# Paged attention on one core: keys stored turned and loaded page by page

### Which function is being tuned?

```python
q = rope(rmsnorm(x @ Wq.T)); k = rope(rmsnorm(x @ Wk.T)); v = x @ Wv.T
kc = k_cache[block_table].reshape(B, 512, 8, 128)      # 16 pages of 32 keys each
vc = v_cache[block_table].reshape(B, 512, 8, 128)
scores = einsum('bqhd,bkhd->bhqk', q, concat(kc, k)) * SCALE   # masked by length
o = einsum('bhqk,bkhd->bqhd', softmax(scores), concat(vc, v))
x = x + o @ Wo.T
x = x + layer1(x); x = x + layer2(x); x = x + layer3(x)
```

### What does the change do?

The cache of keys is laid out on the host as one block of 128 x 64 values (32 keys of each of two heads) for each group and page, already with the head dimension on the partitions. The kernel loads the 16 pages of a batch with 16 transfers of 32 KB, at addresses that the issuing engine reads from a table of pages: batches 0 and 1 of a round are issued by SyncE, 2 and 3 by ScalarE, in its steps 0 to 4. TensorE no longer turns keys, ScalarE no longer copies them out of PSUM, and GpSimd gathers values alone (1 KB a row instead of 2 KB). The score matmul reads the pages in place, with a stride. Some scratch memory that lay in the old buffers moves to the new ones.

```diff
+KEYS_AT = {0: (2, range(0, 8)), 1: (2, range(8, 16)), 2: (3, range(0, 6)), 3: (3, range(6, 12)), 4: (3, range(12, 16))}
...
-        kv = sb("kv", [P, BT, CH, 2 * GH * D])
-        kT = sb("kT", [P, 2, L])
+        kT = sb("kT", [P, BT, NPP, GH * PSIZE])
+        vv = sb("vv", [P, BT, CH, GH * D])
+        pages = sb("pages", [1, B * NPP], I32)
...
+            sp.dma_start(pages[:], t["pages"]).then_inc(s["pages_in"], 16)
+            sp.wait_ge(s["pages_in"], 16)
+
+            SP_B = 2
+
+            def load_keys(m, g, i, b, first=False):
+
+                if not first:
+                    sp.wait_ge(s["s_psum"], (m - 1) * PAIRS + GH * (b + 1))
+                    sp.sem_inc(s["sync_waits"], 1)
+                _, pgs = nc.values_load_multi_w_load_instructions(
+                    pages[:, bass.ds((i * BT + b) * NPP, NPP)], engines=[mybir.EngineType.SP], min_val=0, max_val=PAGES - 1,
+                    skip_runtime_bounds_check_because="the table holds pages of the cache")
+                for j, page in enumerate(pgs):
+                    sp.dma_start(kT[:, b, j, :], t["kT"][bass.ds(g * PAGES + page, 1)].rearrange("a p n -> (a p) n")
+                                 ).then_inc(s[f"kt_in{b}"], 16)
+
+            for b in range(2):
+                load_keys(0, 0, 0, b, True)
+            sp.wait_ge(s["w_lo_done"], 3 * HALVES)
+            for b in range(2, BT):
+                load_keys(0, 0, 0, b, True)
             sp.wait_ge(s["ropes_made"], 1)
             sp.dma_start(t["ropes"], ropes.rearrange("p t f d -> p (t f d)")).then_inc(s["ropes_out"], 16)
             sp.wait_ge(s["zeroed"], 2)
...
-            def load_round(m, i, store=True, load=True, landing=()):
+            def load_round(m, i, kg, ki, store=True, load=True, landing=()):
 
 
                 sp.wait_ge(s["x_lo_done"], m)
...
                 sp.dma_start(x_in[:], t["xT"][bass.ds(i, 1)].rearrange("a p k n -> p (a k) n")).then_inc(s["xt_in"], 16)
                 if store:
                     store_stream(m - 3, i + (TILES - 3))
+                for load_part, g, part in landing:
+                    load_part(g, part)
+                if kg is not None:
+                    load_keys(m - 1, kg, ki, 0)
                 if load:
                     load_stream(m - 2, i + (TILES - 2))
                 load_deltas(m - 1)
-                for load_part, g, part in landing:
-                    load_part(g, part)
-
+                for b in range(1, 2) if kg is not None else ():
+                    load_keys(m - 1, kg, ki, b)
                 sp.wait_ge(s["multiplied"], 3 * m)
                 sp.sem_inc(s["sync_waits"], 1)
                 sp.dma_start(rope[:].rearrange("p f d -> p (f d)"), t["ropes"][:, bass.ds(i * (4 * D), 4 * D)]).then_inc(s["rope_in"], 16)
+                for b in range(2, SP_B) if kg is not None else ():
+                    load_keys(m - 1, kg, ki, b)
                 load_values(m - 1)
...
-                        po.indirect_dma_start(out=kv[:, b, c, :], out_offset=None, in_=t["kv"],
+                        po.indirect_dma_start(out=vv[:, b, c, :], out_offset=None, in_=t["v"],
...
-            def keys(n, i):
-
-                act.wait_ge(s["kt_psum"], n * PAIRS + (i + 1))
-                nc.scalar.copy(kT[:, i % 2, :], bank(KT)).then_inc(s["kt_sb"], 1)
...
+            def pages_of(n, ki, b):
+                act.wait_ge(s["pages_in"], 16)
+                act.wait_ge(s["s_psum"], n * PAIRS)
+                act.sem_inc(s["act_waits"], 1)
+                return nc.values_load_multi_w_load_instructions(
+                    pages[:, bass.ds((ki * BT + b) * NPP, NPP)], engines=[mybir.EngineType.Activation], min_val=0, max_val=PAGES - 1,
+                    skip_runtime_bounds_check_because="the table holds pages of the cache")[1]
+
+            def load_keys(kg, b, j, page):
+                act.dma_start(kT[:, b, j, :], t["kT"][bass.ds(kg * PAGES + page, 1)].rearrange("a p n -> (a p) n")
+                              ).then_inc(s[f"kt_in{b}"], 16)
+
+            def round_(n, kg=None, ki=None, last=False, new=None, weights={}, output_weights={}):
                 for i in range(PAIRS + 2):
...
+                    if i in KEYS_AT and kg is not None:
+                        b, part = KEYS_AT[i]
+                        if part[0] == 0:
+                            pgs = pages_of(n, ki, b)
+                        for j in part:
+                            load_keys(kg, b, j, pgs[j])
...
-            def keys(n, i):
-
-                b, h = divmod(i, GH)
-                if h == 0:
-                    pe.wait_ge(s[f"kv_in{b}"], (n + 1) * (16 * CH))
-                pe.wait_ge(s["kt_sb"], n * PAIRS + i)
-                for c in range(CH):
-                    ins = nc.tensor.transpose(bank(KT)[:, P * c:P * (c + 1)], kv[:, b, c, D * h:D * (h + 1)], ident[:])
-                ins.then_inc(s["kt_psum"], 1)
...
-                    if i + 1 < PAIRS:
-                        keys(n, i + 1)
                     if i < PAIRS:
                         b, h = divmod(i, GH)
                         if i == 0:
                             pe.wait_ge(s["kn_sb"], n + 1)
                             pe.wait_ge(s["qt_sb_v"], n + 1)
-                        pe.wait_ge(s["kt_sb"], n * PAIRS + (i + 1))
+                        if h == 0:
+                            pe.wait_ge(s[f"kt_in{b}"], (n + 1) * (16 * NPP))
                         pe.wait_ge(s["s_done"], n * PAIRS + i)
-                        mm(bank(SC), qT[:, h, b, :], kT[:, i % 2, :], start=True, stop=True)
+                        mm(bank(SC).rearrange("p (j k) -> p j k", j=NPP), qT[:, h, b, :], kT[:, b, :, PSIZE * h:PSIZE * (h + 1)],
+                           start=True, stop=True)
...
-        "kv": np.concatenate([cache(L0_cond_k_cache), cache(L0_cond_v_cache)], axis=2).reshape(GROUPS * PAGES * PSIZE, -1),
+        "v": cache(L0_cond_v_cache).reshape(GROUPS * PAGES * PSIZE, -1),
+        "kT": np.asarray(L0_cond_k_cache).reshape(PAGES, PSIZE, GROUPS, GH, D).transpose(2, 0, 4, 3, 1).reshape(GROUPS * PAGES, D, -1),
+        "pages": table.reshape(1, -1),
```

More of the change, by code:

```diff
@@ L139, in bank @@
             return psum[:, 512 * b:512 * b + n]
-        SC, PT, KT, O, MA, MB = 0, 2, 4, 5, 6, 7
+        SC, PT, O, MA, MB = 0, 2, 5, 6, 7
         names = """consts_in params_in big_in rows_ready tabs_in xt_in w_in w1_in w2_in wo_in vnew_in wq_loaded
             x_hi_done x_lo_done w_hi_done w_lo_done wo_hi_done wo_lo_done w_parts wo_parts ropes_made ropes_out rope_in stream_in acc_in acc_out x1_in ot_hi
-            pool_waits vector_waits sync_waits kv_in0 kv_in1 kv_in2 kv_in3 kv_used0 kv_used1 kv_used2 kv_used3 zeroed
-            rows_now_in0 rows_now_in1 rows_now_in2 rows_now_in3 mix_in rows_v angles
-            kt_psum kt_sb s_psum s_done p_sb pt_psum pt_sb pv_done o_sb ot_psum ot_sb
+            pool_waits vector_waits sync_waits act_waits kv_in0 kv_in1 kv_in2 kv_in3 kv_used0 kv_used1 kv_used2 kv_used3 zeroed
+            rows_now_in0 rows_now_in1 rows_now_in2 rows_now_in3 kt_in0 kt_in1 kt_in2 kt_in3 pages_in mix_in rows_v angles
+            s_psum s_done p_sb pt_psum pt_sb pv_done o_sb ot_psum ot_sb
             qt_psum qt_sb_a qt_sb_v kn_psum kn_sb proj_psum raw_a raw_v v_sb crossed multiplied
@@ L159, in build @@
         wo_stage = stage[:].rearrange("p (h n) -> p h n", h=QH // WO_PARTS)
-        w_stages = [w_stage, wq_in[:].bitcast(F32).rearrange("p (k n) -> p k n", k=KC), kv[:, 1]]
-        ropes = kv[:, BT // 2:BT].rearrange("p b c (f d) -> p (b c) f d", f=4)
-        x2T, x3, x3T, y = (kv[:, j] for j in range(4))
+        w_stages = [w_stage, wq_in[:].bitcast(F32).rearrange("p (k n) -> p k n", k=KC),
+                    kT[:, 2:4].rearrange("p b j n -> p (b j n)").rearrange("p (k n) -> p k n", k=KC)]
+        ropes = vv[:].rearrange("p b c n -> p (b c n)").rearrange("p (t f d) -> p t f d", t=TILES, f=4)
+        kT_tiles, vv_tiles = (b[:].rearrange(pat).rearrange("p (h t n) -> p h t n", h=2, t=WAVE)
+                              for b, pat in ((kT, "p b j n -> p (b j n)"), (vv, "p b c n -> p (b c n)")))
+        x2T, x3, x3T, y = kT_tiles[:, 0], kT_tiles[:, 1], vv_tiles[:, 0], vv_tiles[:, 1]
         x2T = x2T.rearrange("p t (k n) -> p t k n", k=KC)
@@ L186, in _ @@
             sp.dma_start(cols[:], t["c_cols"]).then_inc(s["params_in"], 16)
-            sp.dma_start(kT[:, 0, 0:B * CH].bitcast(I32), t["tbl_rep"]).then_inc(s["params_in"], 16)
+            sp.dma_start(pT[:, 0, 0:B * CH].bitcast(I32), t["tbl_rep"]).then_inc(s["params_in"], 16)
             sp.dma_start(small[:, 0, :].bitcast(I32), t["len_rep"]).then_inc(s["params_in"], 16)
@@ L283, in _ @@
             load_output_weights(0, 0)
-            load_round(1, 1, store=False, load=False)
+            load_round(1, 1, None, None, store=False, load=False)
             sp.wait_ge(s["stream_in"], 16)
             load_stream(0, 0, True)
```

(40 more changed lines are left out.)

### What does the profiler show before the change?

One profiled execution on the slowest core, in us unless ns is written; L12 is line 12 of the kernel. 1 busy time (PEld: TensorE's weight loads), 2 busy tenths in 40 slices (PEclk: granted clock), 3 DMA queues, 4 the chain that ended last, 5 costly groups with the idle time before them and its releaser, 6 DMA issues.

```text
span 1477.4 us, 27429 instructions
## 1 busy us (share of the span) xinstructions
PE 1401.6 (95%) x8626; PEld 1141.6 (77%) x8626; DVE 799.7 (54%) x1522; ACT 766.7 (52%) x1978; POOL 688.8 (47%) x721
## 2 busy tenths in 40 slices
PE   2799999999999999999999999999999999999798
PEld 1578888887878888887878887887887888888664
DVE  7665455556565554456565544556665455555322
ACT  2465555555565555455565554556665545555311
POOL 6355444445544444555444444554444455544400
PEclk9899999999999999999999999999999999999899
DMA  6654444466554444566554455545554555444411
GB/s 252 232 187 135 146 143 147 152 220 214 175 150 145 145 150 154 173 202 197 168 165 143 153 160 174 174 163 185 178 174 147 166 174 173 126 140 139 138 36 57
DMA packets 82920, 238.27 MB, mean 161 GB/s; under 512 B 14848, under 2 KB 19584, under 8 KB 77472
## 3 DMA queue, kind: packets, MB, share of 16 engines
q0 software_dynamic: 41216, 134.38, 30.0%
q1 hardware_dynamic: 41664, 103.50, 20.2%
HBM read 221.05 MB, written 14.68 MB: 160 GB/s over the span
## 4 chain that ended last, share of the span: by engine, by line
PE 72%; issue 7%; POOL 7%; ACT 5%; DMA 4%; DVE 2%; POOLq 0%; ACTq 0%; DVEq 0%
PE psum L931 11%; PE psum L948 11%; PE psum L918 7%; PE psum L885 6%; PE psum L875 6%; PE psum L873 6%; POOL kv_sb L373 6%; PE psum L874 6%; PE psum L980 4%; DMA kv_sb<-kv,rows_now_sb 4%; PE psum L982 4%; PE psum L981 4%; ACT qrope_sb L444 2%; PE psum L1024 2%; PE psum L949 2%
## 5 line engine op out<-in xcount | busy, mean ns | idle before, releaser
L373 POOL DMA_INDIRECT kv_sb<-kv,rows_now_sb x512 | 570.1, 1113 | 228.2 <-issue 123.7
L713 DVE CUSTOM_DVE_ANT_0 sc_sb<-psum,mask_sb 128x544 f32<-128x544 f32 x256 | 185.4, 724 | 296.8 <-PE psum L949 285.6
L481 ACT COPY pT_sb<-psum 128x640 f32<-128x640 f32 x256 | 177.7, 694 | 218.7 <-PE psum L918 216.8
L931 PE MATMUL psum<-kv_sb,pT_sb 128*128 128x128 f32 x2048 | 273.9, 277 | 1.6 <-ACT pT_sb L481 1.6
L948 PE MATMUL psum<-kT_sb,qT_sb 128*128 128x512 f32 x512 | 263.5, 596 | 9.0 <-DVE bias_sb L713 9.0
L460 ACT COPY kT_sb<-psum 128x512 f32<-128x512 f32 x256 | 149.8, 585 | 219.9 <-PE psum L885 211.6
L931 PEld LDWEIGHTS psum<-kv_sb,pT_sb 128*128 128x128 f32 x2048 | 249.0, 192 | 8.1 <-ACT pT_sb L481 8.1
L487 ACT ACTIVATE probs_sb<-sc_sb,bias_sb 128x544 f32<-128x544 f32 x256 | 193.2, 755 | 54.7 <-DVE bias_sb L713 54.5
L341 POOL TENSOR_SCALAR varr_sb<-ssq_sb 128x10 f32<-128x10 f32 x32 | 7.2, 225 | 454.1 <-ACT qrope_sb L444 454.1
L949 PEld LDWEIGHTS psum<-kT_new_sb,qT_sb 128*128 128x128 f32 x512 | 97.6, 191 | 122.9 <-issue 122.9
L918 PE MATMUL psum<-ident_sb,probs_sb 128*128 128x128 f32 x1280 | 189.6, 279 | 0.0
(11 more groups left out here) (118 smaller groups left out, 1951.7 us busy)
## 6 DMA issues: line engine op xcount, KB each, us to landing
wq_in_sb<-wq SPq DMA_DIRECT2D x32, 1024.0 KB, 6.6
stage_sb<-wqkv SPq DMA_DIRECT2D x10, 1024.0 KB, 6.0
x_in_sb<-xT SPq DMA_DIRECT2D x32, 256.0 KB, 3.3
kv_sb<-kv,rows_now_sb POOLq DMA_INDIRECT x512, 5.2
stage_sb<-wo SPq DMA_DIRECT2D x8, 1024.0 KB, 5.1
acc_sb<-stream SPq DMA_DIRECT2D x32, 256.0 KB, 3.1
stream<-acc_sb SPq DMA_DIRECT2D x32, 256.0 KB, 2.8
rope_sb<-ropes SPq DMA_DIRECT2D x31, 256.0 KB
```

What stands on the lines that cost most here:

```text
L373: po.indirect_dma_start(out=kv[:, b, c, :], out_offset=None, in_=t["kv"], in_offset=bass.IndirectOffsetOnAxis(ap=rows_now[:, b, c:c + 1], ...
L481: nc.scalar.copy(pT[:, j % 2, :], psum[:, 512 * PT:512 * PT + PCOLS]).then_inc(s["pt_sb"], 1)
L713: nc.vector.tensor_tensor_reduce(out=sc[:, i % 2, :], in0=psum[:, 512 * SC:512 * SC + KEYS], in1=mask[:, i // GH % 2, :], scale=-SCALE, sc ...
L931: ins = mm(bank(O)[:, D * (j % HALF):D * (j % HALF + 1)], pT[:, j % 2, P * c:P * (c + 1)], vals, start=(c == 0), stop=(c == CH))
```

### How long did it take before?

| | us |
|---|---|
| median of 3 runs (lowest to highest) | 1479.82 (1478.14 to 1480.26) |
| span of the profiled execution, whose own time is not listed beside it | 1477.4 |
| TensorE matmuls busy | 1401.6 (95% of the span) |
| VectorE busy | 799.7 (54%) |
| ScalarE busy | 766.7 (52%) |
| GpSimd busy | 688.8 (47%) |
| transfers of GpSimd's queue, share of the 16 DMA engines | 30.0% (134.38 MB) |
| transfers of SyncE's queue, share of the 16 DMA engines | 20.2% (103.50 MB) |

### Did it help?

The kernel now needs 5.3% more time.

The changed kernel takes 1558.71 us (median of 4 runs, 1552.10 to 1566.89) against 1480.04 us before: ratio 1.0532, 95% interval 1.0496 to 1.0569. It is 79 us slower.

A forecast was written before the change was run, and what follows sets the result against it. TensorE was taken to bound the rounds, busy 1401.6 of 1477.4 us. 1480 - 113 (turns) + 75 (ScalarE late, start) gave about 1442 us; predicted 1445 us, range 1375 to 1560.

The forecast's parts named there:

- the slower rival: ScalarE issues cost 0.6 us or more, some 6 us late each round, late keys: 190 us lost, 1555 us; slower 0.42.
- the forecast's own sum: Whole kernel: 1480 - 113 + 75 = about 1442 us.
- TensorE's turns leave: Four turning matmuls of a pair leave TensorE's gapless stream: 0.44 us each pair, 113 us over 256 pairs.
- ScalarE late by its issues: ScalarE's first five steps: late by step four, delaying the exponential TensorE needs; 1 to 3 us a round, 30 to 90 us.
- SyncE's added issues: 32 page loads a round on SyncE, which mostly waits: harmless, apart from a few us at the start.
- An issue costs 0.44 to 0.6 us: ScalarE's 32 page loads: 14 to 19 us a round before registers are read, against 4.7 us of copies removed.
- A few us at the start: Kernel start: the first 64 loads precede the store of the rotation factors, costing a few us.

### Why was the prediction wrong?

The prediction was 1445 us, a gain of 35; measured were 1558.7, a loss of 79. That lies just inside the range, up to 1560, but by the slower rival and not by the forecast's own sum. Term by term, each measured by taking it off in turn (ScalarE's issues first, then SyncE's order; what is left is the turns):

| term of the forecast | forecast, us | measured, us |
|---|---|---|
| TensorE's turns leave | -113 | -69 |
| ScalarE late by its issues | +30 to +90, taken as about +75 with the start | +85 |
| SyncE's added issues | a few, at the start alone | +60 |

The turns' figure is the remainder: the kernel with both other causes taken away (1411.1 us) against the one before. ScalarE's 85 and SyncE's 60 come from the traces' rounds.

- *Four turns are worth 0.44 us on TensorE, 113 us in sum.* The size per step held (a step with a projection fell from 5.88 to 5.45 us), the sum was too large. With ScalarE's issues cut to two a round a plain round fell from 42.0 to 39.4 us, 2.6 instead of 3.5: at the end of a round the turns had covered a wait, and TensorE's wait for the normalised outputs grew from 7.9 to 28.3 us, 0.6 us a round; the other 0.3 us are not accounted for. With SyncE's order mended as well the whole kernel was 69 us under the one before (1411.1 us).
- *An issue costs 0.44 to 0.6 us, 14 to 19 us a round on ScalarE.* Right: the issue itself takes 0.34 us, and in a row they come every 0.49 us (8 in 3.92 us), with two small register instructions between.
- *ScalarE loses 1 to 3 us a round, 30 to 90 us.* The sum, 85 us, lies inside, near the upper end, but not where it was looked for. A plain round lost 1.4 us, 26 us over the 18 of them. The rest, 59 us, lies in the 12 rounds around the changes of group, in which ScalarE also splits weights: the issues push the splits back, VectorE waits for a split 4 to 5 us in its program order, takes the scores late, and TensorE waits 5.3 us for VectorE. Four such rounds cost 20 us more than with two issues a round.
- *On SyncE, which mostly waits, the added issues are harmless.* This step failed outright, and with the turns' sum it turned the forecast gain into a loss. SyncE has time, but its list is worked off in order: 64 first key loads kept the second round's tokens back until 69.57 us (48.89 before), and putting 32 of them later gave 20 us. At each change of group the keys stood behind weight loads that wait for the staging buffer, and TensorE stood still for about 10 us; once ScalarE had few issues, mending that order gave 40 us. The wait for the staging buffer stood in the trace of before (its two loads of weights took 18.26 us), with no keys behind it.
- *A few us at the start* were 21, nearly all of them SyncE's. At the forecast's own 0.44 to 0.6 us the 64 issues there are 28 to 38 us.
- *The way to be slower: ScalarE about 6 us late in every round by issues of 0.6 us or more, keys landing late, 1555 us.* The sum came close by chance. Keys of ScalarE's batches did land late, but by 34 us in 25 waits, about 1.2 us in a plain round; plain rounds lost 1.4 us to the issues, not 6. The rest sat in the 12 rounds around the changes of group and in the first.

The main cause of the loss is the issuing on ScalarE: with its loads issued as two a round, of the same bytes and rows of 256 B, the kernel took 1456.6 us, 102 less than the changed one and 24 less than the one before. Some 14 of the 102 are SyncE's, which had 30 issues less at the start. It was not mainly the traffic: with 32 issues of 16 rows instead of 128 it still took 1542.2 us. The second cause is SyncE's order: with the two issues and the order mended it took 1411.1 us. The amounts hold for this order of taking off; with ScalarE's 32 issues in place, moving the weight loads behind the keys gave nothing (1564.4 us). The kernels with two issues load fixed pages, so they show where the time went and are no replacement.

The Trainium skill, "DMA: Bandwidth & Descriptors", section "Issuing engines are not separate DMA queues", says that starting transfers from several engines saves only the sequencer's time to start them, which is usually small beside the transfer. Here that time was what mattered: 16 us of issues a round on ScalarE, whose issues have 9% of the chain that ended last.

What stays open: how much of ScalarE's share is the issues and how much the reading of page numbers, which left with them. The trace bounds it: two reads of 1.02 us a round beside some 16 us of issues. How a kernel would do with all 64 loads on SyncE was not tried.

### What carries over to other kernels?

Count a transfer split into many by its issues on the engine that issues them, and check the sum in the round in which that engine does its rarest extra work, not in the plain one. An idle queue is not free either: look at what each new entry stands behind, and at what stands behind it, above all where an entry waits for a buffer. When two causes hide each other, mending the second alone can show nothing (1564.4 us with the weight loads moved, 1558.7 without) and yet be worth 40 us with the first gone.

### What did the runs show of the hardware?

Rows of 256 B, with two issues a round: ScalarE's queue moved 32.5 MB in 127,968 packets at 10.6% of the 16 engines' time, which works out at 1455.2 x 16 x 0.106 / 127,968 us = 19 ns of one engine for a packet.

In and after TensorE's long waits the granted clock was lower, and part of each loss is that. Stretches of the changed kernel (us, busy us of the engines, granted clock, DMA share, GB/s): a plain round, the two rounds before and at a change of group, and the 2.1 us behind TensorE's wait of 5.29 us:

```profile
588.57:629.18 40.61, 38.52 (x232) 31.17 (x231) 22.14 (x45) 17.96 (x54) 20.97 (x22) 1.00 0.58 157
669.95:716.78 46.83, 40.64 (x232) 32.73 (x232) 24.26 (x47) 20.36 (x56) 21.03 (x23) 0.93 0.45 132
716.78:774.43 57.65, 42.36 (x232) 33.57 (x232) 26.63 (x50) 21.92 (x58) 19.73 (x23) 0.85 0.60 169
...
709.50:711.60 2.10, 2.07 (x4) 1.04 (x5) 1.69 (x3) 0.84 (x2) 0.00 (x0) 0.50 0.94 339
```

The same 232 matmuls are busy for 38.5, 40.6 and 42.4 us; the mean granted clock is 1.00, 0.93 and 0.85 of full speed. Behind the wait of 5.29 us two score matmuls took 2.08 us, twice their 1.02, at a granted clock of 0.50, the lower of the two levels (1.2 of 2.4 GHz). By these rows the stalls of such a round cost about 2 to 4 us more than their own length (40.6 and 42.4 busy instead of 38.5).
